# Graph layer stack: the last layer's attention coefficients as the larger of two exponentials

### What is the reference?

```python
Xw = X @ Wv + bv
sj = Xw @ aw[:d, 0]
si = Xw @ aw[d:, 0]
e = leaky_relu(sj[:, None, :] + si[:, :, None] + ab[0], negative_slope=0.2)
alpha_matrix = A * exp(e)
transition = alpha_matrix / (sum(alpha_matrix, axis=-1, keepdims=True) + 1e-12)
H = 0; Xk = X
for k in range(3):
    H = H + Xk @ Wk[k] + bk[k]
    Xk = transition @ Xk
out = relu(H)
```

### What was edited?

The exponential of the larger argument is the larger of two exponentials. ScalarE makes exp(0.8 si + sj) straight from the row `si8`, and one small exp(0.2 sj) per pair of row blocks (`esj`); VectorE takes the maximum of the two and multiplies by the adjacency in one operation for each tile of 128 x 512. The `leaky` steps leave VectorE's order, and `sj` is one column operation where there were two.

```diff
-WEIGHTS_DVE = ("X0 S0 X1 S1 X2 S2 H0 X3 S3 H1 X4 S4 R0 H2 R1 X5 S5 H3 X6 S6 R2 H4 X7 S7 R3 L0 H5 R4 H6 "
-               "L1 H7 P0 R5 R6 L2 P1 R7 W0 L3 P2 W1 L4 P3 W2 L5 P4 W3 L6 P5 W4 L7 D0 Y0 Y1 Y2 Y3 P6 W5 "
+WEIGHTS_DVE = ("X0 S0 X1 S1 X2 S2 H0 X3 S3 H1 X4 S4 R0 H2 R1 X5 S5 H3 X6 S6 R2 H4 X7 S7 R3 H5 R4 H6 "
+               " H7 P0 R5 R6 P1 R7 W0 P2 W1 P3 W2 P4 W3 P5 W4 D0 Y0 Y1 Y2 Y3 P6 W5 "
                "P7 W6 W7")
...
-                    sp.wait_ge(mul3_done, i * NV + s - 9)
+                    sp.wait_ge(mul3_done, i * NT + 2 * (s - 9))
...
             def exp3(i, v):
                 mb, n = pair(v)
-                act.wait_ge(sj_done, i * NB + mb.stop)
+                if v == 0:
+                    act.wait_ge(res_done, i * RES + L2 + NB)
+                    act.wait_ge(si_read, i * 2 + 1)
+                elif v == NV // 2:
+                    act.wait_ge(si_read, i * 2 + 2)
+                if v < NV // 2:
+                    act.wait_ge(sj_done, i * NB + mb.stop)
+                    sc.activation(esj[:, mb], sj[:, mb], ACT.Exp, scale=0.2).then_inc(esj_done, 1)
                 for m in range(mb.start, mb.stop):
-                    act.wait_ge(leaky_done, i * NT + 2 * v + m - mb.start + 1)
-                    sc.activation(a_work[:, m, n], a_work[:, m, n], ACT.Exp,
-                                  bias=sj2[:, m:m + 1]).then_inc(e3_done, 1)
+                    sc.activation(a_work[:, m, n], si8[:, n], ACT.Exp, bias=sj[:, m:m + 1]).then_inc(e3_done, 1)
...
             def w_split(i, v):
                 mb, n = pair(v)
-                act.wait_ge(mul3_done, i * NV + v + 1)
+                act.wait_ge(mul3_done, i * NT + 2 * v + 2)
...
-                ve_.tensor_scalar(sj8[:, j:j + 1], last, s0[:], 0.8, ALU.add, ALU.mult)
-                ve_.tensor_scalar(sj2[:, j:j + 1], last, s0[:], 0.2, ALU.add, ALU.mult).then_inc(sj_done, 1)
+                ve_.tensor_scalar(sj[:, j:j + 1], last, s0[:], None, ALU.add).then_inc(sj_done, 1)
...
             def res3a(i, j):
+                dve.wait_ge(g1_done, i * NB + j + 1)
...
             def product3(i, v):
                 mb, n = pair(v)
                 adj_loads(i, NV + v)
-                dve.wait_ge(e3_done, i * NT + 2 * v + 2)
-                ve_.tensor_tensor(a_work[:, mb, n], a_work[:, mb, n], adj_in[:, v % 2],
-                                  ALU.mult).then_inc(mul3_done, 1)
-
-            def leaky(i, v):
-                mb, n = pair(v)
-                dve.wait_ge(sj_done, i * NB + mb.stop)
-                dve.wait_ge(si_read, i * 2 + v // (NV // 2) + 1)
+                dve.wait_ge(esj_done, i * BPC + v % BPC + 1)
                 for m in range(mb.start, mb.stop):
-                    ve_.tensor_scalar(a_work[:, m, n], si8[:, n], sj8[:, m:m + 1], 0.0,
-                                      ALU.add, ALU.max).then_inc(leaky_done, 1)
+                    dve.wait_ge(e3_done, i * NT + 2 * v + m - mb.start + 1)
+                    ve_.scalar_tensor_tensor(out=a_work[:, m, n], in0=a_work[:, m, n], scalar=esj[:, m:m + 1],
+                                             in1=adj_in[:, v % 2, m - mb.start], op0=ALU.max,
+                                             op1=ALU.mult).then_inc(mul3_done, 1)
```

More of the change, by code:

```diff
@@ L175, in gnn_program @@
         g = sb("g", [P, NB])
-        sj8 = sb("sj8", [P, NB])
-        sj2 = sb("sj2", [P, NB])
+        sj = sb("sj", [P, NB])
+        esj = sb("esj", [P, NB])
         den = sb("den", [P, NB])
@@ L208, in gnn_program @@
         si_done, si_read = sem("si_done"), sem("si_read")
-        leaky_done, e3_done = sem("leaky_done"), sem("e3_done")
+        esj_done, e3_done = sem("esj_done"), sem("e3_done")
         mul3_done, whi_done, wlo_done = sem("mul3_done"), sem("whi_done"), sem("wlo_done")
@@ L818, in _ @@
                     steps = {"X": res, "S": lambda i, j: stats(i, l, j), "H": lambda i, j: ht(i, l, j),
-                             "R": right3 if l == 3 else lambda i, j: right(i, l, j), "L": leaky, "P": product3, "W": w_split, "Q": divide2, "D": divide, "Y": res3a}
+                             "R": right3 if l == 3 else lambda i, j: right(i, l, j), "P": product3, "W": w_split, "Q": divide2, "D": divide, "Y": res3a}
                     for what, j in order.split():
```

### Where does the old version spend its time?

One profiled execution on the slowest core, in us unless ns is written; L12 is line 12 of the kernel. 1 busy time (PEld: TensorE's weight loads), 2 busy tenths in 40 slices (PEclk: granted clock), 3 DMA queues, 4 the chain that ended last, 5 costly groups with the idle time before them and its releaser, 6 DMA issues.

```text
span 1589.6 us, 29234 instructions
## 1 busy us (share of the span) xinstructions
PE 1551.3 (98%) x11164; PEld 1444.5 (91%) x11164; DVE 1047.4 (66%) x2470; ACT 789.0 (50%) x1649; POOL 402.1 (25%) x888
## 2 busy tenths in 40 slices
PE   6999999999999999999999999999999999999999
PEld 5899998999989999899998999989999899998998
DVE  5655957559575586746867478674775738766484
ACT  4543736347363473534635355453654537455371
POOL 6122141222312222132322224122250222502211
PEclk9999999999999999999999999999999999999999
DMA  4210302103121031210211102120121201212021
GB/s 133 80 54 1 107 27 80 54 1 107 41 67 54 1 107 40 67 54 15 93 54 55 53 28 81 54 86 22 42 75 58 94 1 56 65 54 67 1 70 38
DMA packets 54986, 88.92 MB, mean 56 GB/s; under 512 B 3392, under 2 KB 21440, under 8 KB 54848
## 3 DMA queue, kind: packets, MB, share of 16 engines
q1 hardware_dynamic: 53472, 85.87, 16.7%
q10 hardware_dynamic: 1376, 1.18, 0.3%
HBM read 78.65 MB, written 8.39 MB: 55 GB/s over the span
## 4 chain that ended last, share of the span: by engine, by line
PE 65%; DVE 19%; DMA 5%; issue 5%; ACT 4%; POOL 2%; ACTq 0%; DVEq 0%; SPq 0%
PE ps L863 21%; PE ps L864 20%; PE ps L865 20%; DMA adj_in<-adjT_dram 5%; PE ps L875 3%; DVE a_work L732 3%; DVE a_lo L725 3%; DVE a_lo L747 2%; DVE a_work L741 2%; DVE p_lo L717 2%; DVE p_work L713 1%; ACT a_work L521 1%; POOL nmr L355 1%; POOL rstd L353 1%; DVE bn L608 1%
## 5 line engine op out<-in xcount | busy, mean ns | idle before, releaser
L863 PE MATMUL ps<-r_hi,a_hi 128*128 128x256 f32 (+1 forms) x2048 | 587.3, 287 | 5.5 <-DVE x L649 2.4
L865 PE MATMUL ps<-r_hi,a_lo 128*128 128x256 f32 (+1 forms) x2048 | 576.3, 281 | 0.0
L864 PE MATMUL ps<-r_lo,a_hi 128*128 128x256 f32 x2048 | 576.2, 281 | 0.0
L863 PEld LDWEIGHTS ps<-r_hi,a_hi 128*128 128x128 f32 x2048 | 385.6, 188 | 15.9 <-issue 11.7
L864 PEld LDWEIGHTS ps<-r_lo,a_hi 128*128 128x128 f32 x2048 | 387.5, 189 | 3.4
L865 PEld LDWEIGHTS ps<-r_hi,a_lo 128*128 128x128 f32 x2048 | 386.6, 189 | 0.0
L351 POOL TENSOR_SCALAR ve<-mv 128x1 f32<-128x1 f32 x248 | 47.7, 192 | 1076.3 <-DVE mv L610 1069.6
L453 ACT ACTIVATE h<-x,nmr,rstd 128x256 f32<-128x256 f32 x192 | 116.2, 606 | 205.5 <-POOL nmr L355 203.7
L614 DVE TENSOR_TENSOR ht_lo<-ps,ht_hi 128x256 fp32r<-128x256 f32 x256 | 106.9, 418 | 156.7 <-ACT ht_hi L458 156.3
L458 ACT CAST ht_hi<-ps 128x256 fp32r<-128x256 f32 x256 | 94.9, 373 | 140.0 <-PE ps L875 139.9
L863 PE MATMUL ps<-r_hi,p_hi 128*128 128x258 f32 x512 | 148.9, 291 | 13.1 <-DVE p_lo L717 12.7
(11 more groups left out here) (122 smaller groups left out, 3251.9 us busy)
## 6 DMA issues: line engine op xcount, KB each, us to landing
adj_in<-adjT_dram SPq DMA_DIRECT2D x128, 512.0 KB, 3.7
out_dram<-x SPq DMA_DIRECT2D x15, 512.0 KB, 3.0
x_in<-x_dram SPq DMA_DIRECT2D x7, 1024.0 KB, 5.7
x_in<-x_dram SPq DMA_DIRECT2D x4, 256.0 KB, 5.3
w_raw<-w_dram SPq DMA_DIRECT2D x1, 512.0 KB, 7.2
wk_raw<-wk_dram SPq DMA_DIRECT2D x1, 512.0 KB, 8.0
bk_raw<-bk_dram SPq DMA_DIRECT2D x1, 384.0 KB, 8.4
wk_raw<-wk_dram ACTq DMA_DIRECT2D x1, 256.0 KB, 3.8
```

What stands on the lines that cost most here:

```text
L863: mm(out, a_hi_, b_hi, start=first, stop=False)
L864: mm(out[:, 0:b_lo.shape[-1]], a_hi_, b_lo, start=False, stop=False)
L865: return mm(out, a_lo_, b_hi, start=False, stop=last)
```

### How long did it take before?

| what | value |
|---|---|
| time, median of 3 (range) | 1595.21 us (1593.71 to 1595.26) |
| the profiled execution: its time, its span | 1591.38 us, 1589.6 us |
| TensorE (PE) busy | 1551.3 us, 98% |
| VectorE (DVE) busy | 1047.4 us, 66% |
| ScalarE (ACT) busy | 789.0 us, 50% |
| granted TensorE clock, whole span | 0.999 |
| `leaky` on DVE, 128 x 512, L741 | x128, 479 ns each |
| `exp3` on ACT, 128 x 512, L521 | x128, 816 ns each |
| `product3` on DVE, 128 x 1024, L732 | x64, 1217 ns each |
| `w_split` on ACT (L527), on DVE (L747), 128 x 1024 | x64 each, 1124 ns, 1218 ns |
| another product of two tensors on DVE, 128 x 512, L713 | x128, 691 ns each |

### Did it help?

About level: a run takes 0.19% more time than it did.

The changed kernel takes 1596.59 us (median of 14, 1592.77 to 1598.67); the kernel before took 1593.66 us beside it (median of 14, 1592.14 to 1595.26). The ratio is 1.0019, with a 95% interval of 1.0011 to 1.0027: slower by about 3 us, 0.2%.

What follows compares the result with a forecast made beforehand. TensorE was taken to bound the kernel, busy 1551.3 of 1589.6 us. About +0.2 us per graph over 8 graphs gave +1.6 us on 1595.2, rounded down to 1596.0 us, range 1591.5 to 1599.5.

Steps and rivals of the forecast that it cites:

- the two terms: Last layer: its first sums come 0.2 us later less 0.1 us; the wait for pair 5's low half grows 0.1 us.
- The case held likeliest: Whole kernel: time changes by no more than 0.2%, chance 0.60.
- VectorE's saving stays off the path: VectorE, all pairs: roughly 0.8 us less per pair, 6 to 7 us per graph, little of it on TensorE's path.
- three small exponentials ahead of the second si copy: ScalarE before the last layer's sums: at 0.06 us each, they make the copy of the row's second half 0.2 us later.
- a column operation that VectorE is spared: VectorE, per row block: one 0.2 us operation fewer; statistics before the row copy no longer wait behind it, giving back 0.1 us.
- it acts through the si copy: Start of the last layer's sums: it needs the copy of the row's second half on full ScalarE, 0.2 us later.
- two fused operations: VectorE after the normalisations: about 1.3 us against one 1217 ns product, so the wait for pair 5's low half grows 0.1 us.
- both waits for a low half vanish: TensorE, last layer: freed VectorE gives back 0.6 us per graph, about 1590.5 us; chance 0.18 of over 0.2% faster.

### Why was the prediction right, and where its terms were short?

It forecast 1596.0 us, likeliest a change within 0.2%, from +0.2 us per graph; measured were 1596.59 us and a ratio of 1.0019. The range and the mechanism held; the two terms were too small, and together they were 0.44 us per graph.

That the two times lie only 0.6 us apart is in part luck. The forecast started from 1595.2 us, the median of three executions, and rounded its own sum of 1.6 us down to 0.8 us; the kernel before took 1593.66 us beside the changed one, and the change cost 2.9 us. The high start and the small terms made up for each other. The case held likeliest came out just so: 0.19%, with an interval from 0.11 to 0.27%.

- That TensorE bounds the kernel and VectorE's saving stays off the path: right. VectorE works 41 us less (5.2 us per graph, where 6 to 7 us were forecast) and TensorE gets nothing of it. With the maximum left out and the small exponentials in the first graph only, `leaky` still gone, the kernel took 1594.32 us beside 1593.94 us for the kernel before.
- That three small exponentials ahead of the second si copy (ScalarE's copy of the second half of the row si) delay the last layer's first sums on TensorE, by 0.2 us less 0.1 us for a column operation that VectorE is spared: right in kind, mis-sized. Each takes 0.09 to 0.10 us of ScalarE, not 0.06 us, so three take 0.27 us; what came back is about 0.03 us, by which seven graphs came earlier than before the change when the maximum and their small exponentials were left out; that the spared column operation gave it was not shown by itself. Net it is 0.24 us per graph, 1.9 us in all. Five in place of one, 12 more of them per graph ahead of that copy, moved the first sums by another 1.1 us per graph and raised the time to 1606.65 us. The 0.06 us was read off an exponential of one column from PSUM; these read two columns from SBUF. The Trainium skill, page "ScalarE: Activation LUTs", section "What ACT_TABLE_LOAD costs", gives 186 ns plus 0.833 ns per column for an operation whose scale and bias are immediate numbers and an overlap of about 93 ns between neighbours. An estimate from that page is 186 + 2 - 93 = 95 ns for the small exponential, and the trace comes near (0.10 us from its start to the next); its listed duration (251 to 365 ns) is longer than the page's 188 ns, and for the one-column exponential from PSUM the same estimate, 94 ns, is above the measured 0.06 us.
- That it acts through the si copy: only for a part. TensorE's idle time just ahead of the first sums grew by 0.09 us per graph, from 0.11 to 0.20 us; the rest of the 0.24 us comes earlier. The first two pairs' exponentials delay the last row blocks' copies, and TensorE waits for those before it comes to the si copy: with five small exponentials for one, the wait for the copy grew to 0.6 us only, while the first sums came 1.34 us late.
- That two fused operations (maximum and product of 512 columns) take 0.1 us longer than one product of twice the length, and that TensorE's one wait per graph, for the low half of pair 5, grows by as much: mis-sized, since the single duration taken was another operation's (691 ns) and this one has 747 ns. The low half starts 1.32 us after the start of the two instead of 1.13 us after that of the one, and the wait before pair 5 grew by that 0.19 us. From its start to the next the 691 ns product held VectorE 0.61 us, the new operation 0.66 us; so by an estimate from these 2 x 0.61 - 1.13 = 0.09 us of it is the split into two, and 0.10 us the other operation. With one product in their place that wait fell back to 2.3 us in all, and the time to 1595.40 us. The Trainium skill, page "VectorE: DVE Perf Modes", section "The TRN2 errata — SBUF-src ops pay a fixed extra latency per instruction", says that one large tile pays the fixed part once and many small ones each time; the trace agrees in direction, though its 0.19 us hold the change of operation as well as one instruction more.
- That, against the forecast, the saved time could let both waits for a low half vanish (about 1590.5 us): not as written, and there is one such wait per graph, not two; but the price is near to what VectorE's order held back. With pair 6's product and pair 5's split moved ahead of the four normalisations the wait was gone and the kernel took 1591.13 us.

The main cause, then: the change takes work from VectorE where VectorE has, behind the fixed order of its work, nothing to do with the time (its idle time before the normalisations grew from 0.26 to 2.65 us in one graph), and adds 0.24 us per graph on ScalarE and 0.20 us on VectorE at the two places that release TensorE. Eight graphs make 3.5 us, of which 0.3 us come back elsewhere; the times differ by 2.9 us. With one product in place of the two operations and the small exponentials in the first graph only, nothing of the loss was left (1594.32 us).

### What carries over to other kernels?

An engine off the path that was made lighter gave nothing back here as long as its order kept the work that others wait for behind a wait of its own: look for the idle time that the saving turns into, and move into it what the bounding engine waits for. On an engine that is full up to a release, price every small operation by the distance from its start to the next start in a like operation, with the same kind of source; the duration in the profile is too long, and a neighbour of another form can be too short. Replacing one long instruction by two of another kind, half as long, lengthened the chain behind it by 0.19 us although VectorE's work fell by 41 us in all; take the duration from the same operation where there is one, and count the extra instruction.

### What was not expected of the hardware?

An exponential of two columns is listed with 251 to 365 ns and costs its engine only 0.09 to 0.10 us among others; the one-column exponential read from PSUM cost 0.06 us. The set-up of the same code ended 4.4 us apart in the two profiled executions (the first score matmul at 31.29 us before and 35.65 us after). The traces differ there in TensorE's granted clock: in the stretches from 10 to 20, 20 to 30 and 30 to 40 us it was 1.00, 0.83 and 1.00 before and 0.83, 0.81 and 0.85 after, so the changed kernel's set-up ran longer at the lower of the two levels, 1.2 GHz. In both traces TensorE had stood idle ahead of or around each fall (3.6 us before; 1.9 and 5.1 us after). How much of the 4.4 us the clock makes, and what sets its course, was not tried.
